# Zeroing two PSUM banks from VectorE, and splitting the sorted messages through PSUM, in a three-layer graph network

### Which function is being tuned?

```python
x = feature_vector
for k in range(3):
    e = edge_vector @ edge_W[k] + edge_b[k]
    msg = relu(x[src] + e)
    agg = segment_sum(msg, dst, num_segments=n)
    z = (1.0 + eps[k]) * x + agg
    h = z @ W1[k] + b1[k]
    h = relu((h - bn_mean[k]) * rsqrt(bn_var[k] + BN_EPS) * bn_g[k] + bn_b[k])
    x = relu(layer_norm(h @ W2[k] + b2[k], ln_g, ln_b))
# at the end: out = layernorm(x_first + x)
```

### What does the change do?

TensorE's `clear` product is dropped. VectorE zeroes the bank with a memset behind its own flush, and TensorE waits for that. A new semaphore `z_summed` counts the flushes for those that read `z_sum`.

For each quad of sorted messages, the relu of ScalarE now runs twice: in float32 into the quad's PSUM bank, and in bf16 into the high halves of `terms`. VectorE's first subtraction works in place in the bank. ScalarE then copies the remainder in bf16 to `rest_s` (`middle_s`, in `widen` between the copies of `hot_s` and `hot_p`), and VectorE's second subtraction reads bank and copy. The second subtraction stands behind the next quad's `add_s`. TensorE's `gather` waits for `s_parts` in place of `s_added` before it fills a bank again.

```diff
             def relu_s(l, j, q):
                 act.wait_ge(s_added, ...)
-                nc.scalar.activation(terms[:, q, :], terms[:, q, :], ACT.Relu).then_inc(s_relu, 1)
+                nc.scalar.activation(bank(q), terms[:, q, :], ACT.Relu).then_inc(s_relu, 1)
+                nc.scalar.activation(high(terms[:, q, :], QUAD * FEAT), terms[:, q, :], ACT.Relu).then_inc(s_relu, 1)
+
+            def middle_s(l, j, q):
+                wait_alone(act, "act", s_rest, l * LAYER_QUADS + j * BLOCK_QUADS + (q + 1))
+                wait_alone(act, "act", s_done, l * LAYER_QUADS + j * BLOCK_QUADS + (q + BLOCK_QUADS - 1))
+                nc.scalar.activation(high(rest_s[:, q % 2, :], QUAD * FEAT), bank(q), ACT.Copy).then_inc(s_mid, 1)
...
                 nc.scalar.activation(hot_s[:, q % 2, :], packed[:, 0:QUAD * SORT_WINDOW], ACT.Copy).then_inc(hs_ready, 1)
+                middle_s(l, j, q)
                 wait_alone(act, "act", p_done, l * LAYER_QUADS + j * BLOCK_QUADS + (q + BLOCK_QUADS - 1))
...
-            def parts(l, j, q):
...
-                dve.wait_ge(s_relu, at + 1)
-                dve.wait_ge(s_done, at + (BLOCK_QUADS - 1))
-                nc.vector.tensor_tensor(left, whole, high(whole, n), ALU.subtract).then_inc(s_rest, 1)
-                dve.wait_ge(s_rest, at + 1)
-                nc.vector.tensor_tensor(last, left, high(left, n), ALU.subtract).then_inc(s_parts, 1)
+            def first_rest(l, j, q):
+                dve.wait_ge(s_relu, quad(l, j, q) * 2 + 2)
+                nc.vector.tensor_tensor(bank(q), bank(q), high(terms[:, q, :], QUAD * FEAT), ALU.subtract).then_inc(s_rest, 1)
+
+            def second_rest(l, j, q):
+                at = quad(l, j, q)
+                dve.wait_ge(s_mid, at + 1)
+                dve.wait_ge(s_rest, at + 1)
+                dve.wait_ge(s_done, at + (BLOCK_QUADS - 1))
+                nc.vector.tensor_tensor(last_s[:, q % 2, :], bank(q), high(rest_s[:, q % 2, :], QUAD * FEAT),
+                                        ALU.subtract).then_inc(s_parts, 1)
 
             def flush(l, j, h, first=False):
...
+                dve.wait_ge(z_summed, l * BLOCKS + (s + 1))
+                nc.vector.memset(z_bank(h), 0.0).then_inc(flushed, 1)
...
                 def turn(q):
-                    parts(l, j, q)
+                    first_rest(l, j, q)
                     if q < BLOCK_QUADS - 1:
                         add_s(l, j, q + 1)
+                        second_rest(l, j, q)
                         add_p(l, j, q + 1)
                     elif not last:
                         add_s(l, j + 1, 0)
+                        second_rest(l, j, q)
                         add_p(l, j + 1, 0)
+                    else:
+                        second_rest(l, j, q)
...
             def gather(l, j, q):
...
-                pe.wait_ge(s_added, v * BLOCK_QUADS + q + 1)
+                pe.wait_ge(s_parts, v * BLOCK_QUADS + q + 1)
...
-            def clear(l, b, cols):
+            def cleared(l, b):
                 pe.wait_ge(flushed, l * BLOCKS + b + 1)
-                nc.tensor.matmul(z_bank(cols), ones_b[0:1, :], zeros_b[:, :],
-                                 start=True, stop=False, skip_group_check=True)
```

More of the change, by code:

```diff
@@ L344, in build @@
         s_relu = sem("s_relu")
+        s_mid = sem("s_mid")
         p_relu = sem("p_relu")
@@ L350, in build @@
         flushed = sem("flushed")
+        z_summed = sem("z_summed")
         w1_ready = sem("w1_ready")
@@ L924, in _ @@
             step(nc.vector.memset(ones_b[:, :], 1.0))
-            for semaphore, value in ((flushed, 2), (es_taken, 1), (ep_taken, 1), (ep_stored[0], 16), (ep_stored[1], 16),
-                                     (g_filled, BLOCK_QUADS), (s_added, BLOCK_QUADS), (s_done, BLOCK_QUADS),
+            for semaphore, value in ((es_taken, 1), (ep_taken, 1), (ep_stored[0], 16), (ep_stored[1], 16),
+                                     (g_filled, BLOCK_QUADS), (s_added, BLOCK_QUADS), (s_parts, BLOCK_QUADS), (s_done, BLOCK_QUADS),
                                      (p_done, BLOCK_QUADS), (gg_taken, BLOCK_QUADS), (g_used, 1)):
@@ L1197, in add_p @@
                 nc.vector.tensor_tensor(mine, rows[:, q, :], mine, ALU.add).then_inc(p_added, 1)
-            def parts(l, j, q):
+            def first_rest(l, j, q):
+                dve.wait_ge(s_relu, quad(l, j, q) * 2 + 2)
+                nc.vector.tensor_tensor(bank(q), bank(q), high(terms[:, q, :], QUAD * FEAT), ALU.subtract).then_inc(s_rest, 1)
+            def second_rest(l, j, q):
                 at = quad(l, j, q)
-                whole, left, last = terms[:, q, :], rest_s[:, q % 2, :], last_s[:, q % 2, :]
-                n = QUAD * FEAT
-                dve.wait_ge(s_relu, at + 1)
+                dve.wait_ge(s_mid, at + 1)
+                dve.wait_ge(s_rest, at + 1)
@@ L1210, in flush @@
             def flush(l, j, h, first=False):
                 s = j * 2 + h
-                dve.wait_ge(flushed, l * BLOCKS + (s + 2))
+                if not first:
+                    dve.wait_ge(z_summed, l * BLOCKS + s)
                 dve.wait_ge((s_done, p_done)[h], quad(l, j, BLOCK_QUADS) + BLOCK_QUADS)
                 if first:
[L1216 to L1219, removed]
@@ L1220, in flush @@
-                nc.vector.tensor_copy(z_sum[:, bass.ds(s * NT + OVERLAP, NT)], z_bank(h)[:, OVERLAP:]).then_inc(flushed, 1)
+                    nc.vector.tensor_copy(z_sum[:, 0:BANK_COLS], z_bank(h)).then_inc(z_summed, 1)
+                else:
+                    nc.vector.tensor_tensor(z_sum[:, bass.ds(s * NT, OVERLAP)], z_sum[:, bass.ds(s * NT, OVERLAP)],
+                                            z_bank(h)[:, 0:OVERLAP], ALU.add)
+                    nc.vector.tensor_copy(z_sum[:, bass.ds(s * NT + OVERLAP, NT)],
+                                          z_bank(h)[:, OVERLAP:]).then_inc(z_summed, 1)
@@ L1222, in node_sum @@
+                dve.wait_ge(z_summed, l * BLOCKS + (s + 1))
+                nc.vector.memset(z_bank(h), 0.0).then_inc(flushed, 1)
             def node_sum(l, t, h, upto, tail=False, zh=zh_cols):
-                dve.wait_ge(flushed, l * BLOCKS + (min(t + 2, BLOCKS) if tail else t + 2) + 2)
+                dve.wait_ge(z_summed, l * BLOCKS + (min(t + 2, BLOCKS) if tail else t + 2))
                 dve.wait_ge(xT_ready, node(l, upto))
@@ L1355, in _ @@
                         build_hots(0, 1, 2)
+                dve.wait_ge(ep_taken, LAYER_QUADS + 1)
+                for h in range(2):
+                    nc.vector.memset(z_bank(h), 0.0).then_inc(flushed, 1)
                 hots_of(BODIES - 3, 3)
@@ L1560, in scatter_s @@
                 pe.wait_ge(hs_ready, v * BLOCK_QUADS + q + 1)
-                pe.wait_ge(s_parts, v * BLOCK_QUADS + q + 1)
+                pe.wait_ge(s_parts, (v + 1) * BLOCK_QUADS + q + 1)
                 for t in range(QUAD):
@@ L1622, in body @@
                 gather(l, j, 2)
-                clear(l, j * 2, 0)
+                cleared(l, j * 2)
                 col = column(0)
                 scatter_s(l, j, 0, col)
-                clear(l, j * 2 + 1, 1)
+                cleared(l, j * 2 + 1)
                 scatter_p(l, j, 0, column(1))
@@ L1645, in body @@
                 else:
-                    pe.wait_ge(s_added, (l + 1) * LAYER_QUADS + BLOCK_QUADS)
+                    pe.wait_ge(s_parts, (l + 1) * LAYER_QUADS + BLOCK_QUADS)
                     for h in range(TAIL):
```

### Where does the old version spend its time?

The page is one execution under the profiler, slowest core; times in us unless marked ns, Lnnn a source line. Parts: engine busy times, 40 slices in busy tenths (PEclk is TensorE's granted clock), DMA queues, the critical chain, the costliest instruction groups (busy, mean ns, idle before and its releaser), DMA issues.

```text
span 1323.6 us, 36958 instructions
## 1 busy us (share of the span) xinstructions
PE 1224.9 (93%) x13818; PEld 1019.4 (77%) x13818; DVE 1030.8 (78%) x1964; ACT 652.0 (49%) x1255; POOL 888.5 (67%) x842
## 2 busy tenths in 40 slices
PE   3999999999987999999995899999996899999995
PEld 1555555555566888989895899999995899999995
DVE  8889988899868989888977466666666658787777
ACT  2666666666633444444442344544442435445543
POOL 0565666678877777777715777777763777777770
PEclk8999999999998999999996899999996999999997
DMA  8787888888988787787784677777775577777771
GB/s 180 243 275 265 278 289 287 299 288 271 310 268 267 242 245 242 247 242 240 235 252 136 208 222 223 224 222 227 227 220 178 169 227 228 239 228 240 237 210 40
DMA packets 253572, 310.05 MB, mean 234 GB/s; under 512 B 53837, under 2 KB 170623, under 8 KB 253415
## 3 DMA queue, kind: packets, MB, share of 16 engines
q1 hardware_dynamic: 205646, 212.37, 51.5%
q0 software_dynamic: 33280, 82.06, 19.4%
q10 hardware_dynamic: 14489, 13.40, 3.9%
HBM read 200.17 MB, written 107.55 MB: 232 GB/s over the span
## 4 chain that ended last, share of the span: by engine, by line
PE 50%; POOL 17%; issue 13%; DVE 13%; ACT 3%; DMA 2%; ACTq 2%; DVEq 0%; SPq 0%; POOLq 0%
PE ps L1545 20%; POOL rows L648 13%; PE ps L1574 5%; PE ps L1564 5%; POOL srt_dram L664 4%; PE ps L1516 3%; PE ps L1518 3%; PE ps L1517 3%; PE ps L1519 3%; PE ps L1520 3%; PE ps L1583 1%; PE ps L1553 1%; DVE terms L938 1%; DVE terms L1096 1%; DMA rows<-table_dram,src_i 1%
## 5 line engine op out<-in xcount | busy, mean ns | idle before, releaser
L648 POOL DMA_INDIRECT rows<-table_dram,src_i x416 | 434.0, 1043 | 188.8 <-issue 152.7
L664 POOL DMA_INDIRECT srt_dram<-region,pos_i x208 | 230.7, 1109 | 148.2 <-ACT region L734 61.7
L648 POOL DMA_INDIRECT rows<-x_dram,src_i x208 | 221.6, 1065 | 66.8 <-issue 59.1
L1545 PE MATMUL ps<-xs,early_words 125*128 125x128 bf16 x2720 | 252.9, 222 | 10.8 <-issue 10.8
L1545 PE MATMUL ps<-xs,region 125*128 125x128 bf16 x2584 | 238.8, 221 | 13.7 <-issue 13.4
L1545 PE MATMUL ps<-xr,early_words 125*128 125x128 bf16 x1360 | 243.2, 221 | 0.0
L1545 PE MATMUL ps<-xr,region 125*128 125x128 bf16 x1292 | 229.5, 220 | 0.0
L1545 PEld LDWEIGHTS ps<-xs,early_words 125*128 125x128 fp8e4 x2720 | 219.2, 99 | 11.2 <-issue 11.1
L1545 PEld LDWEIGHTS ps<-xs,region 125*128 125x128 fp8e4 x2584 | 207.0, 98 | 14.1 <-issue 13.7
L1190 DVE TENSOR_TENSOR terms<-ps,terms 128x512 f32<-128x512 f32 x156 | 107.4, 688 | 134.7 <-PE ps L1545 128.7
L744 ACT ACTIVATE terms<-terms 128x512 f32<-128x512 f32 x156 | 97.3, 624 | 208.6 <-DVE terms L1190 208.6
(11 more groups left out here) (191 smaller groups left out, 2538.7 us busy)
## 6 DMA issues: line engine op xcount, KB each, us to landing
ep_dram<-terms SPq DMA_DIRECT2D x52, 768.0 KB, 4.4
terms<-srt_dram SPq DMA_DIRECT2D x156, 256.0 KB
terms<-ep_dram SPq DMA_DIRECT2D x156, 256.0 KB
early_words<-hotrow_dram SPq DMA_DIRECT2D x156, 104.0 KB
region<-kept_dram SPq DMA_DIRECT2D x13, 576.0 KB
early_words<-kept_dram SPq DMA_DIRECT2D x13, 576.0 KB
region<-kept_dram SPq DMA_DIRECT2D x13, 560.0 KB
early_words<-kept_dram SPq DMA_DIRECT2D x13, 560.0 KB
```

What stands on the lines that cost most here:

```text
L648: pool.indirect_dma_start(rows[:, q, t * FEAT:(t + 1) * FEAT], None, source, bass.IndirectOffsetOnAxis(ap=src_i[:, c:c + 1], axis=0),).the ...
L664: pool.indirect_dma_start(srt, bass.IndirectOffsetOnAxis(ap=pos_i[:, c:c + 1], axis=0), stage_s[:, q, t, :], None).then_inc(scattered[q], 16)
L1545: ins = nc.tensor.matmul(bank(q)[:, c:c + FEAT], hot_g[v % 2][0:SLICE, h, at:at + P], x_part(part, FIRST[t] + k), start=k == 0 and part == ...
```

### What were the times without the change?

| | before |
|---|---|
| median of 3 executions | 1326.71 us (1326.31 to 1330.5) |
| the profiled execution | 1325.45 us, span 1323.6 us |
| PE busy | 1224.9 us (93%), 13818 matmuls |
| DVE busy | 1030.8 us (78%), 1964 instructions |
| ACT busy | 652.0 us (49%), 1255 instructions |
| POOL busy | 888.5 us (67%) |
| L1190 `add_s`, VectorE | x156, 688 ns mean |
| L1206 and L1208 `parts`, VectorE | x156 each, 684 and 698 ns mean |
| L744 `relu_s`, ScalarE | x156, 624 ns mean |
| L759 `hot_p`, ScalarE | x156, 405 ns mean |
| L1553 `clear`, TensorE | x77 recorded, 384 ns median |

### What was predicted before the run?

TensorE was taken to set the pace, waiting only at the node tiles' transposes. About 70 us of new waiting against 28 us of clears, with some stall below its bound, gave about 38 us net: 1365 us, range 1340 to 1385.

### What happened to the run time?

New time over old: 1.0656, so slower.

| | before | after |
|---|---|---|
| median | 1326.51 us (10 runs) | 1413.86 us (1410.86 to 1419.37, 9 runs) |
| ratio to before | | 1.0656, 95% interval 1.0635 to 1.0677 |
| span of the profiled execution | 1323.6 us | 1407.6 us |
| granted TensorE clock, mean | 0.963 | 0.93 |

The change costs 87 us where 38 us were forecast, and the time lies outside the range.

What follows compares the result with a forecast made beforehand.

Steps and rivals of the forecast that it cites:

- What bounds the kernel: In the layers TensorE sets the pace, waiting only at the node tiles' two transposes, with slack about nil (0.16 us late).
- The main cause: ScalarE's remainder copy, ahead of features and scaled rows, waits for VectorE's first subtraction; features begin at about 852.9, before 850.82.
- The slip of the transposes: Scaled rows and transposes slip about 2.6, 2 and 1.8 us in layers 0, 1, 2; about 70 us new waiting.
- I expect some of the stall to be smaller than its bound: Allowance on the new waiting at the transposes, about 70 us against 28 us of clears, giving about 38 us net.
- What fits into idle time: Memsets and the longer way through the parts fit into VectorE's idle time and the gather TensorE has ahead of each scatter.
- The clears: Removing TensorE's 78 clears, on the path that sets the pace, saves 0.31 to 0.40 us each, 24 to 31 us.

### Why the prediction held in its mechanism and failed in its size

The changed kernel lost 87 us (1413.86 us for 1326.51). Most of it is new idle time of TensorE ahead of the transposes of the node tiles, 70 us by the traces, mainly because ScalarE's new copy, with its wait for VectorE, holds up the scaled rows. The low clock behind these waits adds about 35 us. The zeroing and shorter waits elsewhere give back the rest.

**What bounds the kernel: right.** The prediction said that TensorE sets the pace and that it waits only at the transposes of the node tiles, with no slack there. The trace after shows the waits at that place: 75.1 us for ScalarE's scaled rows, where there were 7.1.

**The main cause: right.** The prediction said that ScalarE's copy of the remainder, put ahead of the features and the scaled rows, waits for VectorE's first subtraction, which comes only after the norms. Two runs show it from both sides. With that wait alone put into the kernel before, without any work, the kernel took 1373.89 us against 1327.68 (+46 us). And with all the work kept, but the copy behind the scaled rows and VectorE's second subtraction behind the flushes, the time fell from 1413.86 to 1345.11 us. The wait and the added work are not separate terms, though. In layer 1 the wait alone was 0.99 us; in the changed kernel it is 0.41 us, because the second relu fills 0.6 us of it, and the copy's own time follows. The Trainium skill ("PSUM — Partial Sum Buffer", Engine vs sequencer instructions) says that the queues of ScalarE and VectorE are strict FIFO; these runs agree, since moving two instructions within their queues was worth 69 us.

**The slip of the transposes: right in sum.** Forecast were 2.6, 2 and 1.8 us a body in layers 0, 1 and 2, "about 70 us of new waiting". In steady bodies TensorE idles 3.7, 2.4 and 1.2 us ahead of the transposes against 0.3, 0.2 and 0 before, which is 3.4, 2.2 and 1.2 more. Added up over all 33 bodies, of which the first of layers 1 and 2 do not wait, it is 77 us against 7: 70 us. That the sum fits is partly luck, since layer 0 was forecast too short and layer 2 too long. In layer 0 the building of one-hot matrices, 1.85 us, stands between the statistics and the norms on VectorE, and the prediction put the effect of VectorE's fuller list at 0.6 us without following it through: ScalarE's copy waits 1.94 us there, for 0.41 us in layer 1.

**The step that failed: the sum had no term for TensorE's clock.** The prediction counted the waits at their own length. In layer 0, behind an idle time of 3.7 us, the granted clock fell to 0.50, and the 54 matmuls of the next gather took 5.04 us for 3.10; the transposes took 1.21 us for 0.77. That is 2.4 us for each of 11 bodies, 26 us. In layer 1, behind 2.4 us, five of eleven bodies have such transposes and a slow gather (4.08 us), 24.6 us a body against 23.2, which is 7 us; in layer 2 one gather is slow, 2 us. By these lengths some 35 of the 49 us between forecast and result are the clock. For layer 0 a run shows it: with TensorE kept busy by 56 matmuls of no use in that wait, the gather took 3.10 us, and the kernel 1392.92 us instead of 1413.86, 21 us less. The Trainium skill ("TensorE: Matmul & The Clock Gate", What's actually happening) names an idle state at 1.2 GHz and a busy one at 2.4 GHz; the 0.50 behind the wait and the 1.00 with the wait filled agree. Most of the rest of the 49 us is the late start of layer 0 (first transposes at 454.8 us for 446.7, 3 of these 8 us a wait at the transposes) and the 4 us of the next step.

**"I expect some of the stall to be smaller than its bound": wrong.** This took about 4 us off a net of 42, without a row for it; the stall came out at the full 70 us, and in layer 0 it was larger than forecast.

**What fits into idle time: partly wrong.** The prediction let the longer way through the parts cost nothing beyond the order. With the copy behind the scaled rows and the second subtraction behind the flushes, the kernel is still 1.3% over the kernel before, and 28 us over the kernel before with only the zeroing changed (1316.96 us). The transposes there still wait 1.3 us a body in layers 0 and 1. In layer 1 the trace shows two parts of 0.6 us: VectorE's second subtraction, which now stands ahead of the statistics (1.80 us from `add_s` to the statistics for 1.21), and ScalarE's second relu ahead of the features (2.74 us from the second deviation to the features for 2.12). Neither was taken away by itself. In layer 2 TensorE waits about 0.8 us a body for the second subtraction, ahead of its sums.

**The clears: near in layer 1, wrong in sum.** The prediction gave 0.31 to 0.40 us for each. With only the zeroing changed, a steady body lost 0.42 us for each in layer 1 and 0.24 us in layer 2. But that kernel gained 10 us, not 24 to 31, and in the changed kernel the zeroing gives about 8 us (1413.86 us against 1421.42 with TensorE's clears back). Part of the difference is a wait that the prediction put at nothing: TensorE waits 13.8 us for VectorE's memset in five bodies at the starts of the layers, where it had waited 7.0 us for the flush ahead of its clear. In layer 0, VectorE is busy 213 of 229 us in that kernel, for 206 before, and TensorE's idle time rose by 3.7 us over ten bodies. That the fuller VectorE eats the gain of layer 0 is likely, but no run shows it.

**The sum, as it came out.** From the body lengths: layer 0 +44 us over ten bodies (+30 for all idle time of TensorE, 40.1 us for 9.7; +24 clock; -8 clears, which is 2 us more than the 44), layer 1 +22, layer 2 +7; that is 74 of the 84 us between the spans. Most of the other 10 are the late start of layer 0. With the wait alone in the kernel before, layer 0 starts 5.6 us late already.

### What carries over to other kernels?

When work moves to an engine that is only half busy, ask first what stands behind it in that engine's program order and what its wait is for: a copy of 0.75 us that waits for another engine's late instruction delays everything behind it. Added work ahead of such a step counts at its full length too; by the trace, a relu and a subtraction of 0.6 us each did so here. Moving one end of such a pair only turns the wait round; both ends must stand where their partner is already done. And a repeated wait on TensorE is to be priced with what follows it: read the granted clock behind an existing wait of that length, or count the next group of matmuls at half speed as the upper end of the range.

### What did the runs show of the hardware?

- Waits of nearly the same length were followed by either clock: in the changed kernel, behind 2.4 us in layer 1 the gather took 4.08 us and 3.1 us in turn, behind 3.7 us in layer 0 it took about 5.0 us every time, and behind 1.2 us in the steady bodies of layer 2 it took 3.1 us. The turn is no rule: in the kernel with the wait of layer 0 filled, eight of nine gathers in layer 1 were slow behind 2.1 to 2.4 us. Filling 3.29 us of the wait with matmuls of no use took 21 us off the kernel.
- On ScalarE the relu of 128x512 took 0.58 to 0.60 us from SBUF to PSUM in float32, but 0.76 us to the high halves of words in bf16, and the copy from PSUM to such halves 0.75 us. The relu in float32 within SBUF had taken 0.62 us in the mean.
- On VectorE the memset of a bank (128x512, float32) took 0.48 us. Its subtraction took 0.69 us with one operand and the result in PSUM, as it had with all in SBUF.
- A product of zeros over 512 columns cost TensorE 0.42 us in steady bodies of layer 1, half of the 0.85 us by which a body shortened.
